# Weights copied first, unneeded waits dropped at the start, and attention score rows in pairs

## The chip, the cores and the metric

The kernel runs on one core of a Trainium2 chip. The metric is the device time of one execution in microseconds (us); the figure for a kernel is the median of its runs. The core has a matrix engine (TensorE, PE in the profile, with its weight loads as PEld), a vector engine (DVE), a scalar engine (ACT), GpSimd (POOL) and a queue engine (SP) that issues most transfers. Each takes its instructions strictly in the order in which the program lists them, so an instruction that waits holds back all that stand behind it on its engine.

## The reference, cut to what matters

```python
def layer(x):                      # x: 4 batches x 512 tokens x 256
    x = x + 0.5 * ffn(layernorm(x))
    x = x + attention(layernorm(x))
    return x + 0.5 * ffn(layernorm(x))

def ffn(x):                        # 8 experts, each 256 -> 256 -> 256, all computed
    w = golden_weights(x @ Wr / temperature)        # routing weights, 8 per token
    h = silu(x @ Wg[e]) * (x @ Wu[e])               # for every expert e
    return sum_e w[e] * (h @ Wd[e])

def attention(x):                  # 16 heads of 16, causal
    q, k, v = x @ Wq.T + bq, x @ Wk.T + bk, x @ Wv.T + bv
    return softmax(causal(q @ k.T / 4)) @ v @ Wo.T + bo
```

## The kernel before, in words

**Work.** The two feed-forward passes are eight blocks (2 passes times 4 batches of 512 tokens). A block is 16 chunks: 8 experts times two halves of the hidden width. A chunk `n` has gate products (`g`), up products (`u`), 12 matmuls of 512 columns together, and down products (`d`), 12 matmuls of 256 columns. Every factor is kept as a high and a low part (`_hi`, `_lo`), so each product is three matmuls: high by high, high by low, low by high. Between `u` and `d` a chunk goes through a chain: ACT takes the tanh of the gate (L1047), DVE makes silu and multiplies by up (L1281, L1289), POOL multiplies by the routing weights (L1440), ACT takes the high part (L1055), POOL the low part (L1444).

**Attention.** For each batch there are four groups of four heads. A group's scores are computed twice, from bf16 parts of queries and keys that are stacked along the 96 or 98 contracted rows: once to find each row's maximum (`max`, L924, read by DVE, L1346) and once, transposed, for the exponential (`exp`, L940, read by ACT, L1107). Each of the two passes has ten "rows" per group. A row here fills one 512-column bank of PSUM: it is one matmul of 512 columns, two of 256, or one of 128 and one of 384 (the lists `LAYOUT` and `MAX_ROWS`). Sixteen groups with two passes of ten rows make 320 rows. They are laid among the `g`, `u` and `d` matmuls of the feed-forward blocks.

**Order.** A program on the host writes the order of every engine. `schedule()` gives each item a target place; class `Plan` goes through time with assumed lengths and picks, among the items whose needs are met, the one with the lowest rank. It also hands out the six PSUM banks `ra0` to `ra5`: gate and up products may hold three at a time (five at the start), all else four. The numbers in it (`Q1`, `DOWN0`, the lengths in `add(...)`) only set the order; on the chip semaphores decide when an instruction starts.

**Start.** SP issues the first rows of `x`, then the weights of experts 0, 1 and 2 into three stages; ACT issues the rest of `x`, the routing weights and small vectors. DVE computes mean and variance of the first 512 tokens (L1253 to L1206) and normalises three quarters of them (L1210); ACT normalises the last quarter (item `ln 0 1`, L967). PE transposes both halves of 256 tokens (items `xt 0 0` and `xt 0 1`, L777), ACT evicts each (L1017). The first four matmuls (L810: gate and up, high by high) wait for both halves. Items of the start that the change touches:

- `small` (L976 to L981): ACT waits for `Wr`, for the temperature and for all eight constants of POOL, copies `wr`, and issues two transfers that put the constant −1 into two rows of `k_st`. It stands ahead of `sg 0` (L986), the copy of expert 0's gate and up weights to their high parts.
- `warm` (L880 to L882): 13 products of the identity with itself, whose results nobody reads. They wait for the first rows of `x`:

```python
pe.wait_ge(x_in[0], 16)
for _ in range(WARM):
    mm(ra[0][:, 0:P], ident[:, :], ident[:, :], start=True, stop=True)
```

## Time and profile before

| what | value |
|---|---|
| median of three runs | 739.26 us (738.22, 739.33, 739.26) |
| the profiled execution, whole | 738.23 us |
| its span, first to last instruction | 736.5 us |
| PE busy | 727.9 us, 99% |
| DVE, POOL, ACT busy | 470.9, 418.0, 348.2 us |
| granted TensorE clock | 1.000 as mean over the span |
| transfers | 90.46 MB, 123 GB/s as mean |

The profiled execution lasts 1.7 us longer than its span; the rest lies around the first and the last instruction. Matmuls overlap in a pipeline, so the "us" of a row of matmuls is longer than the distance at which they follow each other: where they run back to back, it is the distance from end to end that PE's time is made of.

### The profile page before, as it was taken

To read this page: it belongs to the slowest core of one execution; us is meant where nothing else is said; L and a number is where in the kernel's file an instruction comes from. 1 tells how busy PE (TensorE), PEld (TensorE's weight loads), DVE (VectorE), ACT (ScalarE), POOL (GpSimd) and SP (SyncE) were. 2 spreads that over 40 slices of the span, in tenths; PEclk is the share of its full clock that TensorE was granted. 3 is DMA by queue.
4 is the path that set the end of the run, shared out by engine and by line. 5 is a ranking of instruction groups with operands and counts; after the bars stand their busy time and mean duration, and the time that the engine had idled before them with its cause. 6 is when DMAs were issued, how large, how long until landed. Compare 5 with 4: busy or idle time off the path is not lost.

```text
span 736.5 us, 13733 instructions
## 1 busy us (share of the span) xinstructions
PE 727.9 (99%) x4698; PEld 587.6 (80%) x4698; DVE 470.9 (64%) x1308; ACT 348.2 (47%) x661; POOL 418.0 (57%) x497
## 2 busy tenths in 40 slices
PE   7999999999999999999999999999999999999998
PEld 6888889877788777777778778777777778888887
DVE  5977966975566757797548657855658534563333
ACT  5447346244475543755435557345454543323222
POOL 3598494454763545845445843464564565656663
PEclk9999999999999999999999999999999999999999
DMA  9464323634233643134542433634322233224321
GB/s 282 142 211 162 116 99 114 190 115 144 75 112 113 169 137 121 59 115 128 172 144 65 138 98 115 178 103 151 103 76 98 89 115 108 80 73 132 119 95 57
DMA packets 69877, 90.46 MB, mean 123 GB/s; under 512 B 13232, under 2 KB 49456, under 8 KB 69808
## 3 DMA queue, kind: packets, MB, share of 16 engines
q1 hardware_dynamic: 67344, 89.01, 39.0%
q10 hardware_dynamic: 2464, 0.58, 0.4%
q8 instruction: 37, 0.61, 0.3%
q14 instruction: 32, 0.26, 0.1%
HBM read 72.36 MB, written 17.04 MB: 121 GB/s over the span
## 4 chain that ended last, share of the span: by engine, by line
PE 97%; DVE 1%; DMA 1%; ACT 1%; issue 0%; ACTq 0%; DVEq 0%
PE ra L816 16%; PE ra L818 16%; PE ra L817 16%; PE dn L841 8%; PE dn L842 8%; PE dn L843 8%; PE ra L924 5%; PE ra L940 5%; PE ra L952 5%; PE ra L777 2%; PE ra L900 1%; PE ra L901 1%; PE ra L902 1%; PE ra L872 1%; PE ra L915 1%; PE ra L913 1%
## 5 line engine op out<-in xcount | busy, mean ns | idle before, releaser
L1440 POOL TENSOR_TENSOR hid<-hid,wb 128x512 f32<-128x512 f32 x124 | 162.8, 1314 | 145.9 <-DVE hid L1289 135.8
L816 PE MATMUL ra<-xt_hi,wgu_hi 128*128 128x512 f32 x508 | 224.3, 442 | 0.3 <-DVE hid_b L1289 0.3
L1444 POOL TENSOR_TENSOR ht_lo<-hid,ht_hi 128x512 fp32r<-128x512 f32 x124 | 161.8, 1307 | 108.1 <-ACT ht_hi L1055 107.7
L818 PE MATMUL ra<-xt_lo,wgu_hi 128*128 128x512 f32 x508 | 200.4, 395 | 0.0
L817 PE MATMUL ra<-xt_hi,wgu_lo 128*128 128x512 f32 x508 | 200.3, 394 | 0.0
L1281 DVE SCALAR_TENSOR_TENSOR hid<-hid,ra 128x512 f32<-128x512 f32 x125 | 85.7, 685 | 112.6 <-ACT hid L1047 111.8
L841 PE MATMUL dn<-wd,ht_hi 128*128 128x256 f32 x496 | 156.3, 315 | 0.0
L1346 DVE CUSTOM_DVE_ANT_0 junk<-ra,mask 128x128 bf16<-128x128 f32 (+3 forms) x256 | 115.5, 486 | 61.7 <-PE ra L924 58.5
L1055 ACT ACTIVATE ht_hi<-hid 128x512 fp32r<-128x512 f32 x124 | 77.9, 628 | 133.3 <-POOL hid L1440 113.2
L842 PE MATMUL dn<-wd,ht_hi 128*128 128x256 f32 x496 | 139.1, 280 | 0.0
L843 PE MATMUL dn<-wd,ht_lo 128*128 128x256 f32 x496 | 139.1, 280 | 0.0
L1107 ACT ACTIVATE probs<-ra 128x512 f32<-128x512 f32 x160 | 94.1, 597 | 66.5 <-PE ra L940 65.9
L818 PEld LDWEIGHTS ra<-xt_lo,wgu_hi 128*128 128x128 f32 x508 | 95.4, 188 | 23.3
L816 PEld LDWEIGHTS ra<-xt_hi,wgu_hi 128*128 128x128 f32 x508 | 96.2, 189 | 15.7 <-issue 1.8
L1047 ACT ACTIVATE hid<-ra 128x512 f32<-128x512 f32 x125 | 74.5, 596 | 70.3 <-PE ra L818 64.0
L817 PEld LDWEIGHTS ra<-xt_hi,wgu_lo 128*128 128x128 f32 x508 | 96.2, 189 | 12.2
L1289 DVE TENSOR_TENSOR hid<-hid,ra 128x512 f32<-128x512 f32 x124 | 85.0, 686 | 31.3 <-PE ra L818 28.1
L841 PEld LDWEIGHTS dn<-wd,ht_hi 128*128 128x128 f32 x496 | 93.9, 189 | 5.7 <-issue 0.8
L842 PEld LDWEIGHTS dn<-wd,ht_hi 128*128 128x128 f32 x496 | 93.7, 189 | 4.2
L843 PEld LDWEIGHTS dn<-wd,ht_lo 128*128 128x128 f32 x496 | 93.5, 189 | 0.0
L924 PE MATMUL ra<-k_st,q_st 96*128 96x128 bf16 (+3 forms) x256 | 60.6, 305 | 0.0
L940 PE MATMUL ra<-q_st,k_st 98*128 98x512 bf16 (+3 forms) x256 | 60.0, 304 | 0.0
(176 smaller groups left out, 823.2 us busy)
## 6 DMA issues: line engine op xcount, KB each, us to landing
wd<-wd_parts SPq DMA_DIRECT2D x56, 512.0 KB, 3.7
wb<-wts_rows SPq DMA_DIRECT2D x63, 256.0 KB, 4.0
qk_parts<-parts SPq DMA_DIRECT2D x32, 192.0 KB, 2.2
q_st<-qk_parts SPq DMA_DIRECT2D x96, 64.0 KB, 2.3
k_st<-qk_parts SPq DMA_DIRECT2D x96, 64.0 KB, 2.3
wd_parts<-wd SPq DMA_DIRECT2D x8, 512.0 KB, 4.3
ctx_rows<-cx SPq DMA_DIRECT2D x16, 256.0 KB, 2.8
stage<-in_Wg SPq DMA_DIRECT2D x8, 256.0 KB, 5.5
```

Of the source, the lines that this page charges most:

```text
L816: mm(b_, w_hi, xt_hi[q % 2][:, c, :], start=c == 0, stop=False)
L817: mm(b_, w_lo, xt_hi[q % 2][:, c, :], start=False, stop=False)
L818: last = mm(b_, w_hi, xt_lo[q % 2][:, c, :], start=False, stop=c == KT - 1)
L841: mm(b_, h_hi, w_hi, start=k == 0 and (i % 2 == 0 or apart), stop=False, skip_group_check=True)
L842: mm(b_, h_hi, w_lo, start=False, stop=False, skip_group_check=True)
L843: last = mm(b_, h_lo, w_hi, start=False, stop=k == CB - 1, skip_group_check=True)
L924: last = mm(o[:, c:c + (i + 1) * P], q_st[0:KROWS, G % NST, hh, i * P:(i + 1) * P], k_st[0:KROWS, G % NST, hh, 0:(i + 1) * P], start=True, ...
L940: last = mm(o[:, c:c + T - j * P], k_st[0:SROWS, G % NST, hh, j * P:(j + 1) * P], q_st[0:SROWS, G % NST, hh, j * P:T], start=True, stop=True)
L1107: nc.scalar.activation(probs[:, r // PB, r % PB, :], o[:, :], ACT.Exp, scale=HD ** -0.5).then_inc(freed, 1)
L1346: ins = nc.vector.tensor_tensor_reduce(out=junk[:, k % NJUNK, c:c + w], in0=o[:, c:c + w], in1=mask[:, T - w:T], scale=1.0, scalar=-3.0e38 ...
L1440: nc.gpsimd.tensor_tensor(tb, tb, wb[m % NWB][:, :], ALU.mult).then_inc(hw_done, 1)
L1444: nc.gpsimd.tensor_tensor(ht_lo[n % NHT][:, :], hidden(n)[:, :], f32(ht_hi[n % NHT][:, :]), ALU.subtract).then_inc(lo_done, 1)
```

## The change

Five edits, and new numbers in the tables.

1. On ACT `sg 0` now stands ahead of `ln 0 1`, and `small` behind it. The two transfers of −1 leave ACT: they become an item `minus` on SP, behind the loads of `x`. On DVE the low part of expert 0's first half (`sg 0`) stands ahead of `small`.
2. The identity products no longer wait for `x`, but for the identity alone, and there are 19 instead of 13.
3. The first four matmuls are split by tokens: four of 256 columns wait for the first half of `xt_hi`, four more (`second`) for the second half.
4. In the planner a `max` or `exp` row with an even number takes two banks' worth of room, and the next item of PE is then the odd row behind it.
5. Normalisations `aln b 1` are bound to follow `aln b 0`.

```diff
-WARM = 13
+WARM = 19
-Q1 = 8.36
-DOWN0, DOWN1 = 3.45, 0.86
+Q1 = 9.16
+DOWN0, DOWN1 = 3.19, 0.87
-    put(-9.47, ("small",))
+    put(-9.3, ("small",))
+    put(1.6, ("minus",))
...
-                if in_use[side] >= (NG_FIRST if first else NG if side == "g" else NA):
+                wanted = 2 if o["pair"] else 1
+                if in_use[side] + wanted > (NG_FIRST if first else NG if side == "g" else NA):
                     return None
...
-                times = [(earliest(k), k) for k in open_[e]]
+                times = [(earliest(k), k) for k in open_[e] if e != "pe" or second in (None, k)]
...
+            if e == "pe":
+                second = o["pair"]
...
-            add("pe", ("g", 0, 0), 0.47, ("act", "xt", 0, 0), ("act", "xt", 0, 1), ("act", "sg", 0), takes=("g", 0))
-            add("pe", ("u", 0, 0), 0.47, takes=("u", 0), then=[("pe", "g", 0, 0)])
+            add("pe", ("g", 0, 0), 0.24, ("act", "xt", 0, 0), ("act", "sg", 0), takes=("g", 0))
+            add("pe", ("u", 0, 0), 0.24, takes=("u", 0), then=[("pe", "g", 0, 0)])
+            add("pe", ("second", "g"), 0.24, ("act", "xt", 0, 1), then=[("pe", "u", 0, 0)])
+            add("pe", ("second", "u"), 0.24, then=[("pe", "second", "g")])
...
-                add("pe", ("max", b, g, r), 0.24, ("sp", "st", b, g), ("pe", "mt") + ago(2) if G >= 2 else None)
+                add("pe", ("max", b, g, r), 0.235, ("sp", "st", b, g), ("pe", "mt") + ago(2) if G >= 2 else None,
+                    pair=("pe", "max", b, g, r + 1) if r % 2 == 0 else None)
...
-                            pe.wait_ge(xhi_done, 2)
+                            pe.wait_ge(xhi_done, 1)
...
-                                    mm(b_, w_hi, xt_hi[0][:, k, :], start=k == 0, stop=False)
+                                    mm(b_[:, 0:HT], w_hi, xt_hi[0][:, k, 0:HT], start=k == 0, stop=False, skip_group_check=True)
...
+                    if kind == "second":
+                        s = it[1] == "u"
+                        if not s:
+                            pe.wait_ge(xhi_done, 2)
+                        for k in range(KT):
+                            mm(rbank((it[1], 0))[:, HT:T], wgu_hi[:, 0, k, s * F:s * F + P], xt_hi[0][:, k, HT:T],
+                               start=False, stop=False, skip_group_check=True)
...
                     if kind == "warm":
-                        pe.wait_ge(x_in[0], 16)
...
-                        for c in range(2):
-                            act.dma_start(k_st[KROWS + c:KROWS + c + 1, :, :, :].rearrange("a s h t -> a (s h t)"),
-                                          minus[48 * c:48 * (c + 1), :]).then_inc(minus_in, 16)
...
+                    if kind == "minus":
+                        sp.wait_ge(consts, CONSTS)
+                        for c in range(2):
+                            sp.dma_start(k_st[KROWS + c:KROWS + c + 1, :, :, :].rearrange("a s h t -> a (s h t)"),
+                                         minus[48 * c:48 * (c + 1), :]).then_inc(minus_in, 16)
```

The start of ACT's list before (`stage` is expert 0's stage in each of these rows up to `wd`, then expert 1's):

```order
L979 ACTIVATE wr<-stage_r 128x144
L981 DMA k_st<-minus 1x48x128 x2
L986 ACTIVATE wgu_hi<-stage_51 128x1024
L967 ACTIVATE xn<-x_res,shift,rstd 128x256
L1017 ACTIVATE xt_hi<-ra 128x2x256 x2
L994 ACTIVATE wd<-stage_51 128x2x256
L986 ACTIVATE wgu_hi<-stage_52 128x1024
L994 ACTIVATE wd<-stage_52 128x2x256
L1023 ACTIVATE xn<-ra 72x512
```

And now, at the same place:

```order
L1001 ACTIVATE wgu_hi<-stage_51 128x1024
L985 ACTIVATE xn<-x_res,shift,rstd 128x256
L997 ACTIVATE wr<-stage_r 128x144
L1032 ACTIVATE xt_hi<-ra 128x2x256 x2
L1009 ACTIVATE wd<-stage_51 128x2x256
L1001 ACTIVATE wgu_hi<-stage_52 128x1024
L1009 ACTIVATE wd<-stage_52 128x2x256
L1038 ACTIVATE xn<-ra 72x512
```

The copy of the weights and the normalisation moved ahead of the copy of `wr`, and no transfer is issued between them any more; from the first eviction of `xt_hi` on the list is the same, up to the place where DVE and POOL begin the routed chunks.

PE's list in the first batch's attention, before: `max` rows (here one of 128 and 384 columns, then one of twice 256) among down products:

```order
L924 MATMUL ra<-k_st,q_st 128x128
L924 MATMUL ra<-k_st,q_st 128x384
L841 MATMUL dn<-wd,ht_hi 128x256
L842 MATMUL dn<-wd,ht_hi 128x256
L843 MATMUL dn<-wd,ht_lo 128x256
L924 MATMUL ra<-k_st,q_st 128x256 x2
L841 MATMUL dn<-wd,ht_hi 128x256
L842 MATMUL dn<-wd,ht_hi 128x256
L843 MATMUL dn<-wd,ht_lo 128x256
L841 MATMUL dn<-wd,ht_hi 128x256
```

And now, near the same place:

```order
L942 MATMUL ra<-k_st,q_st 128x512
L942 MATMUL ra<-k_st,q_st 128x128
L942 MATMUL ra<-k_st,q_st 128x384
L860 MATMUL dn<-wd,ht_hi 128x256
L861 MATMUL dn<-wd,ht_hi 128x256
L862 MATMUL dn<-wd,ht_lo 128x256
L828 MATMUL ra<-xt_hi,wgu_hi 128x512
L829 MATMUL ra<-xt_hi,wgu_lo 128x512
L830 MATMUL ra<-xt_lo,wgu_hi 128x512
L942 MATMUL ra<-k_st,q_st 128x128
L942 MATMUL ra<-k_st,q_st 128x384
L942 MATMUL ra<-k_st,q_st 128x256 x2
```

Two rows now always stand together. Over PE's whole list the 320 rows stood in 257 runs without other matmuls between them, 208 of a single row; now they stand in 149 runs, 138 of two rows and 11 of four. A run that directly follows a matmul of the `g`, `u`, `d`, `x`, `v` or `wo` kind occurred 242 times and now occurs 143 times.

## Rows read from the trace of the kernel before

**Rows 1.** The page: the span, and PE's share of it.

```profile
span 736.5 us, 13733 instructions
...
PE 727.9 (99%) x4698; PEld 587.6 (80%) x4698; DVE 470.9 (64%) x1308; ACT 348.2 (47%) x661; POOL 418.0 (57%) x497
...
PEclk9999999999999999999999999999999999999999
```

**Rows 2.** Waits of PE: engine, line, releaser: us in total, times, longest.

```profile
PE ra L816 <- DVE hid_b L1289: 0.3, 1, 0.3
```

**Rows 3.** Timeline of ACT, the start: start us, us, instruction, [idle before <-releaser].

```profile
7.28 0.32 ACT L979 ACTIVATE wr<-stage_r 128x144 fp32r<-128x144 f32 x1 [1.59 <-DMA temp<-in_temp]
...
8.65 1.06 ACT L986 ACTIVATE wgu_hi<-stage 128x1024 fp32r<-128x1024 f32 x1 [1.04 <-issue]
...
11.00 0.60 ACT L1017 ACTIVATE xt_hi<-ra 128x512 fp32r<-128x512 f32 x1 [0.17 <-PE ra L777]
...
12.97 0.62 ACT L994 ACTIVATE wd<-stage 128x512 fp32r<-128x512 f32 x1
13.82 0.60 ACT L1023 ACTIVATE xn<-ra 72x512 f32<-72x512 f32 x1 [0.23 <-PE ra L872]
14.31 1.05 ACT L986 ACTIVATE wgu_hi<-stage 128x1024 fp32r<-128x1024 f32 x1
15.26 0.59 ACT L1047 ACTIVATE hid_a<-ra 128x512 f32<-128x512 f32 x1
```

**Rows 4.** Timeline of DVE, the start and the first chunks.

```profile
7.94 1.05 DVE L1210 TENSOR_SCALAR xn<-x_res,mv,rstd 128x256 f32<-128x256 f32 x3
...
15.88 0.69 DVE L1281 SCALAR_TENSOR_TENSOR hid_a<-hid_a,ra 128x512 f32<-128x512 f32 x1 [0.65 <-ACT hid_a L1047]
...
23.51 0.68 DVE L1289 TENSOR_TENSOR hid_b<-hid_b,ra 128x512 f32<-128x512 f32 x1
```

**Rows 5.** Timeline of PE and POOL, the start.

```profile
1.22 0.29 POOL L1381 TENSOR_SCALAR_AFFINE_SELECT ident<-ident 128x128 f32<-128x128 f32 x1 [0.23 <-POOL ident L1380]
...
4.12 5.64 PE L882 MATMUL ra<-ident 128*128 128x128 f32 x26 [4.12 <-POOL minus L1389]
...
9.60 1.36 PE L777 MATMUL ra<-ident,xn 128*128 128x128 f32 x8
...
11.65 1.20 PE L810 MATMUL ra<-xt_hi,wgu_hi 128*128 128x512 f32 x4 [0.69 <-ACT xt_hi L1017]
12.69 0.63 PE L872 MATMUL ra<-xt_hi,wr 128*72 128x512 f32 x2
```

**Rows 6.** PE by line and shape from 4 to 9.1 us: busy us, mean ns.

```profile
L882 PE MATMUL ra<-ident 128*128 128x128 f32 x23 | 5.2, 427 | 4.1 <-POOL minus L1389 4.1
```

**Rows 7.** The same view, 22 to 24 us.

```profile
L886 PE MATMUL ra<-ident,wts 128*128 128x128 f32 x8 | 1.1, 274 | 0.0
```

**Rows 8.** SP's issues of transfers, timeline.

```profile
1.78 0.46 SPq L1471 DMA_DIRECT2D stage<-in_Wu  x1
...
4.85 0.94 SPq L1471 DMA_DIRECT2D stage<-in_Wu  x1
```

**Rows 9.** Transfers issued from 1.5 to 2.1 us: KB each, us to landing.

```profile
stage<-in_Wu SPq DMA_DIRECT2D x1, 256.0 KB, 5.0
```

**Rows 10.** The same view, 4.3 to 5.5 us.

```profile
stage<-in_Wu SPq DMA_DIRECT2D x1, 256.0 KB, 7.9
```

**Rows 11.** Timeline of PE, six score rows together and one alone.

```profile
249.19 0.40 PE L818 MATMUL ra<-xt_lo,wgu_hi 128*128 128x512 f32 x1
249.43 0.39 PE L940 MATMUL ra<-q_st,k_st 98*128 98x256 bf16 x2
249.66 1.25 PE L924 MATMUL ra<-k_st,q_st 96*128 96x128 bf16 x8
...
250.98 0.28 PE L843 MATMUL dn<-wd,ht_lo 128*128 128x256 f32 x1
251.10 0.39 PE L924 MATMUL ra<-k_st,q_st 96*128 96x128 bf16 x2
```

**Rows 12.** The chain that ended last, its share by engine.

```profile
PE 97%; DVE 1%; DMA 1%; ACT 1%; issue 0%; ACTq 0%; DVEq 0%
```

More of the change, by code:

```diff
@@ L106, in schedule @@
         put(high[n] + 0.5, ("lo", n))
+    put(-8.06, ("second", "g"))
+    put(-8.05, ("second", "u"))
     for q in range(NBLOCK):
@@ L176, in schedule @@
         meet = [M0 + PERIOD * (b * GR + g) for g in range(GR + 1)]
-        head = meet[0] - (9.86 if b else 8.78)
+        head = meet[0] - (9.88 if b else 8.70)
         s = BATCH + 2 + b
@@ L240, in __init__, with add @@
         self.target, self.ops, self.next = target, {}, {}
-    def add(self, eng, item, length, *needs, port=False, takes=None, frees=None, holds=None, lets=None, kb=0, more=0.0, then=()):
+    def add(self, eng, item, length, *needs, port=False, takes=None, frees=None, holds=None, lets=None, kb=0, more=0.0, then=(), pair=None):
         key = (eng,) + item
         self.ops[key] = dict(eng=eng, item=item, length=length, needs=[n for n in needs if n], port=port, takes=takes, frees=frees,
-                             holds=holds, lets=lets, kb=kb, more=more, then=list(then),
+                             holds=holds, lets=lets, kb=kb, more=more, then=list(then), pair=pair,
                              rank=self.target[item] + FIRST[eng].get(item[0], BEFORE[eng]))
@@ L271, in run @@
         order = {e: [] for e in start}
+        second = None
         def earliest(key):
@@ L388, in plan @@
         add("dve", ("sa", k), 2.2, ("act", "sa", k), port=True)
-    add("act", ("small",), 1.4)
-    add("dve", ("small",), 0.5, ("act", "small"), then=[("dve", "ln", 0, 0)])
-    add("pe", ("warm",), 0.32 * WARM, ("sp", "ldx", 0))
+    add("sp", ("minus",), 1.2, kb=48)
+    add("act", ("small",), 0.35, then=[("act", "ln", 0, 1)])
+    add("dve", ("small",), 0.5, ("act", "small"), then=[("dve", "sg", 0)])
+    add("pe", ("warm",), 0.32 * WARM)
     for n in range(NCH):
@@ L492, in plan @@
         for m in range(2):
-            add("act", ("aln", b, m), 1.0, ("pool", "newton", k, 1), holds=("xn", m))
+            add("act", ("aln", b, m), 1.0, ("pool", "newton", k, 1), holds=("xn", m), then=[("act", "aln", b, 0)] if m else [])
             add("pool", ("xb", b, m), 1.25, ("act", "aln", b, m), port=True)
@@ L527, in plan @@
             for r in range(GB):
-                add("pe", ("exp", b, g, r), row[r % PB], ("act", "mx", b, g))
+                add("pe", ("exp", b, g, r), row[r % PB], ("act", "mx", b, g),
+                    pair=("pe", "exp", b, g, r + 1) if r % 2 == 0 else None)
                 add("act", ("exp", b, g, r), 0.5, ("pe", "exp", b, g, r), ("pe", "pv") + ago(1) if G else None)
@@ L809, in _ @@
                                 if c == 0:
-                                    mm(b_, w_hi, xt_hi[0][:, k, :], start=k == 0, stop=False)
+                                    mm(b_[:, 0:HT], w_hi, xt_hi[0][:, k, 0:HT], start=k == 0, stop=False, skip_group_check=True)
                                 else:
-                                    mm(b_, w_hi, xt_lo[0][:, k, :], start=False, stop=False)
-                                    last = mm(b_, w_lo, xt_hi[0][:, k, :], start=False, stop=k == KT - 1)
+                                    mm(b_, w_hi, xt_lo[0][:, k, :], start=False, stop=False, skip_group_check=True)
+                                    last = mm(b_, w_lo, xt_hi[0][:, k, :], start=False, stop=k == KT - 1, skip_group_check=True)
                         else:
```

14 lines of the change are left out of this document (7 added, 7 removed).

## The prediction

> **What bounds the kernel now.** I read the page first. PE is busy for 727.9 of 736.5 us, and the granted clock is full in all forty slices [rows 1]. The chain that ended last is 97% PE [rows 12]. Then the waits of PE: behind its first matmul there are only two, 0.69 us for the eviction of the second `xt_hi` [rows 5] and 0.3 us for DVE's `hid_b` [rows 2]. From there to the end PE never stands. So time can be gained in two ways only: PE's real work starts earlier, or its matmuls follow each other more closely. A faster ACT or DVE later on gains nothing. A new wait of PE costs its full length, since no slack is left to take it up.
>
> **Start, ACT.** Before, ACT copied `wr` at 7.28, because the temperature had only then landed, then issued the two −1 transfers, and could begin the copy of the gate and up weights only at 8.65, with 1.04 us of "issue" ahead of it [rows 3]. Those weights were there long before: the up weights were issued at 1.78 [rows 8] and landed 5.0 later [rows 9], at 6.8. Now this copy is first: 6.8 to 7.9. ACT's normalisation of the last quarter follows it; it needs DVE's statistics, which end just before DVE normalises at 7.94 [rows 4], so it runs 8.1 to 8.65, and `wr` (0.32) follows to 8.95. ACT is then free when PE's transposes end.
>
> **Start, transposes.** DVE normalises three tiles in 1.05 us from 7.94 [rows 4]; they follow at 0.32, so the second is done at 8.67. PE needs two tiles for the first four transposes. Eight identity products at full clock take 1.05 us with 0.27 for one [rows 7], so they follow at 0.11; four take 3 × 0.11 + 0.27 = 0.60. With 0.1 for the hand-over they end at 9.4, if PE is free. Before they began at 9.60, right behind the identity products [rows 5]. The first eviction then starts at 9.43, the second 0.5 behind it (two of this size follow each other at 14.31 − 13.82 = 0.49 [rows 3]), at 9.93. Before, the second began at 11.00: 1.07 earlier.
>
> **Start, what is late next.** From the second eviction on ACT's list is the same and full. Before, the copy of expert 1's down weights began 1.97 behind it (12.97 − 11.00), and the eviction of the router's products could have followed at +0.5, 13.47, but waited for PE till 13.82 [rows 3]. PE reaches those products now so much earlier that this wait goes too: 9.93 + 1.97 + 0.5 = 12.40. Expert 2's copy follows at +0.49, 12.9, and the first tanh at +0.95 (15.26 − 14.31), 13.85, against 15.26. From this tanh (15.88 on DVE) to `hid_b` at 23.51 [rows 4] DVE works through the router one short step after the other, and PE waits 0.3 for its end [rows 2]. So this chain and not PE sets the time there, and PE gains what the tanh gains: **1.40 us**. Expert 2's up weights land at 4.85 + 7.9 = 12.75 [rows 8, 10], 0.15 ahead of their copy; a gain of more than 1.55 would meet this transfer.
>
> **Start, split products.** Eight matmuls of 256 columns are worth the same columns as four of 512. They let PE begin at 10.1 with the first half. By that PE is at the router's products (12.69 before [rows 5]) about 1.6 earlier. The tanh behind them gains 1.4 only, so the split moves PE's arrival and not the end. I take nothing for it; PE's wait for `hid_b` should grow from 0.3 to about 0.5. The low parts that DVE makes in another order (`sg 0` ahead of `small`) fit between 8.9 and 10.0, where it had an idle piece before: nothing.
>
> **Start, identity products.** They waited for `x` until 4.12 and 26 passes filled PE to 9.6 [rows 5]. The first 23 took 427 ns each in the record [rows 6], against 274 at the higher level [rows 7]; their distance was (5.64 − 0.42)/25 = 0.21 against 0.11. So the engine worked at 1.2 GHz until just before the transposes, after some 5.2 us of work. Now they begin behind the identity's completion at 1.22 + 0.29 = 1.5. Thirty-eight passes: if the level rises again 5.2 us after the start, at 6.8, 25 passes lie before it and 13 × 0.11 behind it, and they end at 8.3, ahead of the transposes. If it rises at 9.3 whatever PE does, they end at 1.6 + 36 × 0.21 + 0.2 = 9.4: the first transposes then end at 10.05, and the gain of the start falls to about 0.7. I take the first: nothing for the rise itself, but it clears PE in time.
>
> The Trainium skill ("TensorE: Matmul & The Clock Gate", Part 1) says that the moment of the rise does not count from the kernel's first matmul and differs between runs of one kernel. The trace, one execution, has it once and can't show that. By this rule some runs of the kernel before had their rise after 9.6 and transposed at the lower level, and the new one has it behind it in nearly every run; the difference of medians would then be larger than the sum below, by up to the 1.0 us that the median lies above the profiled run.
>
> **Other moves at the start.** The −1 transfers are issued by SP (0.65 each there, as on ACT's queue) behind the loads of `x`, which end at about 10.4; SP's next item waits for DVE's low part of the down weights, later than 11.7. Nothing.
>
> **Score rows.** A score row behind a matmul of another kind takes longer than one behind a score row. Six rows together: from the end of the product before (249.19 + 0.40 = 249.59) to the end of the last (249.66 + 1.25 = 250.91) are 1.32. One alone: from 251.26 to 251.49 are 0.23 [rows 11]. So the five further rows take (1.32 − 0.233)/5 = 0.217 each, 16 ns less. The last digit leaves room: 10 to 20 ns. The first score row of a run pays them, and such runs behind a matmul of the other kind fall from 242 to 143: 99 × 16 ns = **1.58 us** (1.0 to 2.0). All of it is PE's own time, so it reaches the end. The price is that two banks must be free at once and that the second row can't be put off. Score rows are evicted in about 0.5 us each, and four banks are theirs: two pairs. If the planner's lengths hold, PE doesn't wait; where a bank comes late, PE stands, up to 0.5 each time. Bounds for this: 0 to 2.5 (sixteen groups with ten pairs, one pair in 32 late by a whole row); I take 0, as the present order has no such wait in 320 rows. The new numbers in the tables and the bound between two normalisations only choose among orders that hold the same matmuls; 0, from −0.2 (there is no more idle time to take than a few tenths) to +1.
>
> **Sum.** 738.23 (the profiled execution, 1.7 more than its span) − 1.40 − 1.58 = 735.25; with a tenth for small new waits **735.4**. That is the time of a run like the profiled one, which is the fastest of three; their median is 1.03 higher, 739.26. Where that distance stays in the new kernel, the median comes at 736.4. Against the median of before the forecast is 0.52% faster.
>
> **Rivals.** (a) *Pairs cost part of what they save.* PE waits for the second bank of a pair now and then. For it: ACT and DVE need about 0.5 for a row that PE makes in 0.22, and a pair comes at once. Against it: no wait in the present order. With three to five waits of 0.4 the time is 736.6 to 737.4. (b) *The clock rises at its own time*, PE is not clear at 8.7, and the start gives 0.7: 736.1. (c) *More than the sum*: the rise of the clock was late in most runs before and PE's rows lose a little more at the borders than I read: 734.6. (d) *Slower.* The pairs hold two of the six banks longer, gate and up products wait for theirs, and the chain of a chunk (tanh to low part, over ACT, DVE and POOL) comes late at the down products. One such wait is about a row's eviction and the queue behind it, 0.6. It decides from five waits on, when the 2.98 of the sum is eaten; one in each of the first ten groups gives 738.23 − 2.98 + 6 = 741.2. Against it: DVE is 64% busy, ACT 47%, POOL 57% [rows 1]. (e) *The change doesn't do what it says at the start*: another transfer holds the copy of the weights beyond 8.6, the start gives nothing, 736.8.
>
> **How the numbers follow.** Forecast 0.60 (734.9 to 736.4), (a) 0.15, (b) 0.06, (c) 0.08, (d) 0.06, (e) 0.05. A measurement of this kernel can tell 0.2%, 1.5 us. Below 737.8 lie the forecast, (b), (c), (e) and nearly all of (a): faster 0.90. Within 0.2%: the rest of (a), a little of (d), 0.06. Slower: 0.04. The range that leaves out a tenth on each side is 734.4 to 737.3.
>
> **What would show each step.** In the new profile: the weights' copy on ACT starts at 6.8; the second eviction of `xt_hi` at 9.9; the first tanh at 13.85; the wait for `hid_b` is 0.4 to 0.6. The identity products start at 1.6 and end before 8.7. PE's waits behind 25 us are still few and sum to less than 0.5. Two score rows behind a product take 0.45. If the tanh is earlier by 1.4 and the span isn't shorter by 3, the pairs failed, and PE's waits will name a bank's evictor (L1107's or L1346's successors). If the pairs' runs are as counted and two rows take 0.47, the 16 ns were misread.

## The result: 0.23% faster, where 0.52% was forecast

The changed kernel takes 736.88 us (median of nine runs, 735.84 to 737.51), the kernel before beside it 738.85 (nine runs). The ratio is 0.9977, 95% interval 0.9969 to 0.9986. A second set of ten runs gave 0.9978 (0.9970 to 0.9987). The profiled execution took 736.52 us against 738.23: 1.71 us gained, where the sum said 2.83 (738.23 − 735.4). So the sign was right and the size was not. Part of that lies in how the 0.52% was formed: it sets the time of a run like the profiled one, 735.4, against the median of three runs, 739.26. Profiled against profiled, the sum is 0.38%, and 1.71 us, or 0.23%, came of it. As a median the prediction named 736.4; it is 736.88.

The page of the changed kernel answers [rows 1, 12] so:

```profile
span 734.8 us, 13763 instructions
...
PE 728.4 (99%) x4714; PEld 592.2 (81%) x4714; DVE 468.0 (64%) x1308; ACT 340.9 (46%) x661; POOL 417.5 (57%) x497
...
PE 91%; DVE 5%; issue 1%; ACT 1%; DMA 0%; POOL 0%; DVEq 0%; ACTq 0%
```

PE is as busy as before, but the chain that ended last now leaves it for 9% of the span instead of 3%. Something behind the start must hold PE. (The share tells where the last long wait lies and not what it costs: from 49.8 us back to the start this chain runs mostly over DVE and ACT.) PE's waits name it (columns as in [rows 2]):

```profile
PE dn L860 <- POOL ht_lo L1459: 0.6, 1, 0.6
PE ra L828 <- DVE hid_b L1304: 0.3, 1, 0.3
PE ra L822 <- ACT xt_hi L1032: 0.3, 1, 0.3
PE ra L942 <- DVE hid L1296: 0.2, 1, 0.2
```

The two in the middle answer waits of before [rows 2, 5], the first and the last are new. (Ahead of these stands the wait for the identity, 1.57 us, shown below.)

**The start.** The timeline of ACT in the changed kernel, against [rows 3]:

```profile
6.75 1.06 ACT L1001 ACTIVATE wgu_hi<-stage 128x1024 fp32r<-128x1024 f32 x1 [1.12 <-DMA stage<-in_Wu]
...
9.55 1.09 ACT L1032 ACTIVATE xt_hi<-ra 128x512 fp32r<-128x512 f32 x2 [0.55 <-PE ra L789]
...
12.51 0.59 ACT L1038 ACTIVATE xn<-ra 72x512 f32<-72x512 f32 x1
...
13.94 0.59 ACT L1062 ACTIVATE hid_a<-ra 128x512 f32<-128x512 f32 x1
```

And that of PE, against [rows 5]:

```profile
1.57 7.20 PE L900 MATMUL ra<-ident 128*128 128x128 f32 x38 [1.57 <-POOL ident L1396]
8.85 1.09 PE L789 MATMUL ra<-ident,xn 128*128 128x128 f32 x8
...
22.92 0.50 PE L828 MATMUL ra<-xt_hi,wgu_hi 128*128 128x512 f32 x1 [0.32 <-DVE hid_b L1304]
```

The weights' copy starts at 6.75 (forecast 6.8), the first tanh at 13.94 (forecast 13.85, before 15.26 [rows 3]). The matmul that waits for `hid_b` is this one in the kernel before:

```profile
24.25 0.50 PE L816 MATMUL ra<-xt_hi,wgu_hi 128*128 128x512 f32 x1 [0.30 <-DVE hid_b L1289]
```

It starts 1.33 us earlier in the changed kernel (forecast 1.40).

**Where the rest went.** I took, for each pair of neighbouring matmuls, the distance between their ends and compared it with the usual one of their kinds (233 ns for a full fp32r product behind another, and so on). What is above is a wait, with the slower first matmul behind it. The last matmul ends 1.70 us earlier. Of this, 1.33 come from the start, so the rest of the kernel gained only 0.37. Behind 30 us the kernel before has three waits of PE, together 0.34 (at 108.2, 109.5 and 302.3 us). The changed one has four: 0.90 at 49.2, 0.12 at 265.3, 0.37 at 316.3 and 0.16 at 361.5, together 1.54. That is 1.20 more, and 0.37 + 1.20 = 1.57 is what is left for the rows in pairs, as forecast (1.58).

**The wait at 49 us.** The chain of waits in the changed kernel (start us, us, what) leads there over DVE and POOL:

```profile
43.08 2.31 DVE wgu_lo L1235
...
46.78 1.30 POOL hid L1455
48.08 1.70 POOL ht_lo L1459
49.83 0.39 PE dn L860
```

POOL's `ht_lo` takes 1.70 there, and 1.30 in most other places; DVE's low part of the weights 2.31, and 1.22 at 22.78 us, where it starts ahead of POOL. The timelines of both engines in the changed kernel show why. First DVE, then POOL:

```profile
22.78 1.22 DVE L1235 TENSOR_TENSOR wgu_lo<-stage,wgu_hi 128x1024 fp32r<-128x1024 f32 x1
...
39.45 1.25 DVE L1276 TENSOR_SCALAR rstd<-var 128x12 int32<-128x12 int32 x1
...
41.93 1.22 DVE L1244 TENSOR_TENSOR wd<-stage,wd 128x512 fp32r<-128x512 f32 x1
43.08 2.31 DVE L1235 TENSOR_TENSOR wgu_lo<-stage,wgu_hi 128x1024 fp32r<-128x1024 f32 x1
45.31 0.67 DVE L1296 SCALAR_TENSOR_TENSOR hid<-hid,ra 128x512 f32<-128x512 f32 x1
...
47.94 0.69 DVE L1244 TENSOR_TENSOR wd<-stage,wd 128x512 fp32r<-128x512 f32 x1
...
23.27 1.89 POOL L1455 TENSOR_TENSOR hid_a<-hid_a,wb 128x512 f32<-128x512 f32 x1 [8.31 <-ACT wb L1056]
...
39.38 1.30 POOL L1459 TENSOR_TENSOR ht_lo<-hid,ht_hi 128x512 fp32r<-128x512 f32 x1 [0.27 <-ACT ht_hi L1070]
41.30 1.30 POOL L1459 TENSOR_TENSOR ht_lo<-hid,ht_hi 128x512 fp32r<-128x512 f32 x1 [0.63 <-ACT ht_hi L1070]
42.56 1.74 POOL L1455 TENSOR_TENSOR hid<-hid,wb 128x512 f32<-128x512 f32 x1
```

DVE's operation on 12 columns begins 0.07 behind POOL's and ends with it, at 40.7: 1.25 us for what takes 0.17 alone. `wd` begins while POOL works until 42.60, and ends 0.55 behind that. POOL's next one is held in its turn (1.74 instead of 1.30), and the low part of the weights ends 1.09 behind POOL's end at 44.30. At 48 us it is the other way round: DVE's `wd` starts first at 47.94, and POOL's `ht_lo` takes 1.70. So it is at 22.78: DVE keeps its 1.22, and POOL's product behind it takes 1.89. In these rows whoever starts second stands until the first is done. DVE's operations that read PSUM (`hid<-hid,ra`) are held nowhere: none of the 257 in this trace takes more than 0.69. The Trainium skill ("SBUF — State Buffer", "SBUF: two separate sides") calls the port pair that VectorE and GpSimd share an exclusive lock: the one that starts first keeps it for its whole instruction, and DVE asks for it in its two-port modes and, against a GpSimd operation that reads SBUF, with two inputs from SBUF. The rows agree: it costs 1.08 us on the smallest operation and 1.09 on the largest.

**The wait at 316 us.** PE in the changed kernel, and DVE beside it:

```profile
315.86 0.40 PE L942 MATMUL ra<-k_st,q_st 96*128 96x128 bf16 x2
316.45 0.39 PE L942 MATMUL ra<-k_st,q_st 96*128 96x128 bf16 x2 [0.19 <-DVE hid L1296]
...
315.70 0.69 DVE L1296 SCALAR_TENSOR_TENSOR hid<-hid,ra 128x512 f32<-128x512 f32 x1
```

This is the pair's price as the prediction described it: the second row of a pair wants a bank that DVE is still reading (`hid` is read until 316.39, and the row starts at 316.45).

### The profile page after: what moved, and what is told of

It is laid out like the page before. It is cut to its first block, busy times and chain, and to the rows that moved or that the text cites. A ratio compares the mean times of both kernels' runs of the same rounds, so it can differ in the third digit from the quotient of the medians.

```text
span 734.8 us, 13763 instructions
## 1 busy us (share of the span) xinstructions
PE 728.4 (99%) x4714; PEld 592.2 (81%) x4714; DVE 468.0 (64%) x1308; ACT 340.9 (46%) x661; POOL 417.5 (57%) x497
## 4 chain that ended last, share of the span: by engine, by line
PE 91%; DVE 5%; issue 1%; ACT 1%; DMA 0%; POOL 0%; DVEq 0%; ACTq 0%
PE ra L828 15%; PE ra L830 15%; PE ra L829 15%; PE dn L860 8%; PE dn L861 8%; PE dn L862 8%; PE ra L970 5%; PE ra L958 5%; PE ra L942 5%; PE ra L789 2%; PE ra L931 1%; PE ra L932 1%; PE ra L933 1%; PE ra L918 1%; PE ra L920 1%
## 5 line engine op out<-in xcount | busy, mean ns | idle before, releaser
L828 PE MATMUL ra<-xt_hi,wgu_hi 128*128 128x512 f32 x508 | 216.2, 426 | 0.3 <-DVE hid_b L1304 0.3
L860 PE MATMUL dn<-wd,ht_hi 128*128 128x256 f32 x496 | 149.3, 301 | 0.6 <-POOL ht_lo L1459 0.6
L861 PE MATMUL dn<-wd,ht_hi 128*128 128x256 f32 x496 | 139.2, 281 | 0.0
L1361 DVE CUSTOM_DVE_ANT_0 junk<-ra,mask 128x128 bf16<-128x128 f32 (+3 forms) x256 | 112.5, 484 | 26.7 <-PE ra L942 26.3
L1122 ACT ACTIVATE probs<-ra 128x512 f32<-128x512 f32 x160 | 88.2, 597 | 51.6 <-PE ra L958 51.3
L1409 POOL TENSOR_SCALAR_AFFINE_SELECT probs<-probs 128x640 f32<-128x640 f32 (+2 forms) x96 | 44.4, 496 | 17.0 <-ACT probs L1122 17.0
L942 PE MATMUL ra<-k_st,q_st 96*128 96x128 bf16 (+3 forms) x256 | 48.2, 303 | 0.2 <-DVE hid L1296 0.2
```

Of the source, the lines that this page charges most:

```text
L828: mm(b_, w_hi, xt_hi[q % 2][:, c, :], start=c == 0, stop=False)
L860: mm(b_, h_hi, w_hi, start=k == 0 and (i % 2 == 0 or apart), stop=False, skip_group_check=True)
L861: mm(b_, h_hi, w_lo, start=False, stop=False, skip_group_check=True)
L942: last = mm(o[:, c:c + (i + 1) * P], q_st[0:KROWS, G % NST, hh, i * P:(i + 1) * P], k_st[0:KROWS, G % NST, hh, 0:(i + 1) * P], start=True, ...
L1122: nc.scalar.activation(probs[:, r // PB, r % PB, :], o[:, :], ACT.Exp, scale=HD ** -0.5).then_inc(freed, 1)
L1361: ins = nc.vector.tensor_tensor_reduce(out=junk[:, k % NJUNK, c:c + w], in0=o[:, c:c + w], in1=mask[:, T - w:T], scale=1.0, scalar=-3.0e38 ...
```

## The experiments

Twelve runs. All ratios are to the kernel before on the same chip. "Span", "first tanh" and "waits" are of one profiled execution each; "all spans" is the median over all executions of the kernel. For the kernel before that median is 736.65 beside the first group (after_again, a, b, c), 736.4 beside the second (e, s, g, f) and 736.7 beside the third (before_again, s2, h, k). "Waits behind 30 us" are taken as above, by the distances of ends.

| kernel | median us (runs) | ratio, interval | span | all spans | first tanh | waits behind 30 us |
|---|---|---|---|---|---|---|
| before, again | 738.45 (11) | 1.0006, 0.9997 to 1.0015 | 736.5 | 736.7 | 15.03 | 0.51 |
| changed, again | 736.70 (10) | 0.9978, 0.9970 to 0.9987 | 735.1 | 734.9 | 14.08 | 1.7 |
| a: start alone, old numbers | 745.14 (5) | 1.0098, 1.0084 to 1.0111 | 744.7 | 743.4 | 14.63 | 6.9 and a slow stretch |
| b: pairs alone | 738.26 (12) | 1.0000, 0.9990 to 1.0009 | 735.1 | 736.55 | 14.54 | 1.3 |
| c: changed, old numbers | 746.19 (4) | 1.0105, 1.0092 to 1.0118 | 744.6 | 744.15 | 14.57 | 8.3 and a slow stretch |
| e: changed, single rows | 738.08 (11) | 0.9996, 0.9988 to 1.0005 | 735.7 | 735.8 | 13.93 | 0.71 |
| s: start in nearly the old order | 738.26 (11) | 0.9998, 0.9990 to 1.0007 | 735.9 | 735.8 | 14.65 | 0.29 |
| s2: start in the old order | 737.69 (11) | 0.9992, 0.9983 to 1.0001 | 735.5 | 735.5 | 13.92 | 0.66 |
| g: identity products late | 738.18 (12) | 0.9999, 0.9990 to 1.0007 | 737.2 | 736.45 | 14.05 | 3.5 |
| f: no halves | 736.33 (10) | 0.9977, 0.9968 to 0.9985 | 734.3 | 734.5 | 14.40 | 0.5 |
| h: changed, two moves | 736.17 (11) | 0.9974, 0.9966 to 0.9983 | 735.0 | 734.3 | 14.11 | 1.5 |
| k: no halves, one move | 736.76 (11) | 0.9980, 0.9971 to 0.9989 | 734.2 | 734.7 | 14.34 | 0.5 |

### First group: start alone, pairs alone, old numbers, the changed kernel again

`a_start_only`: the changed kernel with single score rows, the planner's old numbers and without edit 5. `b_pairs_only`: the kernel before with the planner's pairs and edit 5. `c_after_old_tables`: the changed kernel with the old numbers. All three are planned anew.

```diff
--- changed kernel, as edited for c (and a)
-Q1 = 9.16
-DOWN0, DOWN1 = 3.19, 0.87
+Q1 = 8.36
+DOWN0, DOWN1 = 3.45, 0.86
-(-9.46, -8.8, 0.67, 3.13, 5.47, 7.6, 8.85, 11.24)
+(-9.46, -8.8, 0.67, 3.18, 5.47, 7.6, 9.16, 11.24)
...
--- for a, besides
-                    pair=("pe", "exp", b, g, r + 1) if r % 2 == 0 else None)
```

> The edits of the start alone (weights copied first, constant transfers on SP, identity products at once, split products), with single score rows and every number of the tables as before. Runs of score rows behind another product: 243. Theory (the start's 1.3 us reach the end, and the waits of PE behind 25 us come from the new order, pairs or tables): span 1.3 below the kernel before, PE's waits behind 25 us as few as before (0.3 to 0.4 us together beyond the wait for hid_b), ratio about 0.9982. Rival (an earlier start by itself makes waits, because transfers and POOL's work do not come earlier by as much): a wait of 0.5 us or more between 25 and 60 us, span 0.4 to 0.9 below before.

> The pairs of score rows alone; start and every number of the tables as before. Runs of score rows behind another product: 144. Theory (16 ns each, and 98 of them gone, are 1.57 us of PE's own time; some come back as waits for a second bank): PE's distances by kind as in the changed kernel, waits in the attention of 0.5 to 1 us, span 0.6 to 1.1 below before, no wait of PE between 25 and 60 us beyond hid_b. Rival (the new numbers of the tables are what keeps pairs free of waits): waits of over 1.5 us, span equal to before or above.

> The changed kernel with the old numbers in the tables (Q1, DOWN0, DOWN1, places of the weights' copies, of blocks 2, 5 and 6, and of the attention's head). Theory (the 0.9 us wait at 49.8 us, a down product for POOL's low part, comes from DOWN0 and Q1): this wait is gone or under 0.3, the rest as in the changed kernel, span 0.5 to 0.9 below that of the changed kernel. Rival (the tables were fitted to the pairs): the wait at 49.8 is gone but others of over 1 us stand in the attention, span at or above the changed kernel's.

> The changed kernel once more. Theory (waits of PE come from the order of the lists and are the same in every execution): the waits at 49.8, 265, 316 and 361 us are there again within 0.1 us each. Rival (they hang on when DVE and POOL meet at their shared work, and move from run to run): the same order has waits in other places, and the span differs by 0.3 us or more from 734.8.

Measured: a and c are 1% slower than the kernel before, b is level with it, and the changed kernel repeats itself. Nothing had prepared me for a and c. In both, PE stands once for long. The waits of a, then POOL and SP, and the stretch from 93 to 99 us (us, PE, PEld, DVE, ACT and POOL busy, granted clock, DMA share, GB/s):

```profile
PE dn L858 <- POOL ht_lo L1457: 5.0, 2, 4.7
...
92.36 1.26 POOL L1453 TENSOR_TENSOR hid<-hid,wb 128x512 f32<-128x512 f32 x1 [8.97 <-DMA wb<-wts_rows]
...
86.04 0.40 SPq L1518 DMA_DIRECT2D wts_rows<-wt  x1
88.29 0.35 SPq L1525 DMA_DIRECT2D wb<-wts_rows  x1
...
93.00:99.00 6.00, 4.09 (x16) 3.80 (x17) 1.38 (x2) 0.63 (x1) 4.32 (x4) 0.50 0.07 22
```

The expert weights of a block go through DRAM: `wt` is stored to `wts_rows` and read back as `wb`, POOL multiplies by `wb`, and the down products need POOL. In a, POOL starts with `wb` at 92.36, while PE stands from 90.2 to 94.9. The same two issues and POOL's first product behind them in the kernel before:

```profile
84.53 0.34 SPq L1500 DMA_DIRECT2D wts_rows<-wt  x1
...
85.97 2.52 SPq L1507 DMA_DIRECT2D wb<-wts_rows  x2
...
90.13 1.29 POOL L1440 TENSOR_TENSOR hid<-hid,wb 128x512 f32<-128x512 f32 x1 [2.04 <-DMA wb<-wts_rows]
```

And in the changed kernel, where POOL starts as late as in a (92.64) and PE still doesn't stand, since its order has other products there:

```profile
87.99 0.33 SPq L1520 DMA_DIRECT2D wts_rows<-wt  x1
89.42 0.81 SPq L1527 DMA_DIRECT2D wb<-wts_rows  x2
...
92.64 2.55 POOL L1455 TENSOR_TENSOR hid<-hid,wb 128x512 f32<-128x512 f32 x2 [2.31 <-DMA wb<-wts_rows]
```

The long wait costs 5.12 us in a and 5.67 in c. It has a second price: while PE stands the granted clock falls to half (0.50 in the row above, 1.2 instead of 2.4 GHz), and it is there from 92.8 to 99.6 us. A full product then takes 194 ns more, and together they cost about 2 us (an estimate: the products follow each other at 427 instead of 233 ns from 94.9 to 99.6). So the new numbers, to which I gave 0, are what keeps the start and the pairs, planned together, from being a loss: c and the changed kernel differ in them alone, by 746.19 against 736.70, 9.5 us. They don't make this chain shorter, as POOL's start at 92.64 shows. They put PE's other work where the chain over DRAM is still under way.

In c another thing was late besides. The copy of the first weights on ACT starts only at 8.30, because their transfer took 6.5 us from issue to landing and not 4.9, and the first tanh is 0.63 later than in the changed kernel. In the other ten traces of the new start this copy begins between 6.48 and 6.95.

b has the pairs' saving in its trace (its part behind the start is 0.68 shorter), and the same two waits that the changed kernel has at 316.4 (0.35) and 361.7 (0.16). Neither is there in e, s or s2, which have single rows. So about 0.5 us of waits belong to the pairs themselves. But this trace is of the fastest of b's twelve executions, with a span 1.4 below their median, and half of that is its start: the first tanh stands at 14.53, against 15.26 and 15.03 in the two traces of the kernel before, which starts in the same way.

Against the expectations: for a, neither theory nor rival had a loss. b has waits of 1.3 where 0.5 to 1 was expected. In c the wait at 49 us is gone, as its theory said, and larger ones came, as its rival said. The changed kernel, run again, has its waits in the same places and sizes (0.90, 0.16, 0.36, 0.16), as its theory said.

### Second group: the start in the old order, no pairs, late identity products, no halves

`s_start_in_old_order`: the kernel before with the start's edits written in by hand behind its own plan. The plan took the length of the identity products from their new number, so that it wasn't quite the old one. `e_after_no_pairs`: the changed kernel, new numbers, single rows. `g_old_warm`: the changed kernel and its order, but 13 instead of 19 steps of identity products, behind `x`. `f_no_split`: the changed kernel and its order, first products whole.

```diff
--- e
-                    pair=("pe", "max", b, g, r + 1) if r % 2 == 0 else None)
-                    pair=("pe", "exp", b, g, r + 1) if r % 2 == 0 else None)
--- g
-WARM = 19
+WARM = 13
                     if kind == "warm":
+                        pe.wait_ge(x_in[0], 16)
--- f
-mm(b_[:, 0:HT], w_hi, xt_hi[0][:, k, 0:HT], start=k == 0, ...)
+mm(b_, w_hi, xt_hi[0][:, k, :], start=k == 0, ...)
-                            pe.wait_ge(xhi_done, 1)
+                            pe.wait_ge(xhi_done, 2)
```

> The kernel before with its order item by item, and only the start changed in place: weights copied ahead of the router's weights on ACT, the constant transfers on SP behind the loads of x, 19 identity products without a wait, first products by halves. No pairs, no planning anew. Theory (the start's gain goes through to the end where the order is kept, since all chains come earlier together; the 5 us wait near 90 us comes from an order planned with a start that is too optimistic about the router of the second block): span 1.2 to 1.4 below the kernel before, no wait of over 0.4 us behind 30 us, ratio 0.998. Rival (PE's lead alone makes it, whatever the order: transfers of weights and the router's chain don't come earlier): a wait of 1 us or more near 90 us or before, and a span less than 0.6 below.

> The changed kernel with single score rows, planned anew with the new numbers. Runs of score rows behind another product: 246 against 143. Theory (a pair's row saves 16 ns, some 0.7 us come back as waits for banks): PE's own time up by 103 x 16 ns = 1.65 us, the waits at 316 and 361 us gone, the wait of 0.9 at 49 us still there, span 0.8 to 1.2 above the changed kernel (about 736.0). Rival (the new numbers were fitted to pairs): other waits of over 1 us come up, span over 737.

> The changed kernel with the identity products as before: 13 of them, behind the first rows of x. Order otherwise the same. Theory (the identity products matter by the moment at which the clock rises: where it rises late, the transposes are late or slow): first tanh 0 to 0.8 us later than in the changed kernel depending on the execution, median 0.3 to 0.8 above the changed kernel's 736.8. Rival (the transposes wait for DVE's normalised tiles in any case): first tanh within 0.1 us of the changed kernel's, same time.

> The changed kernel with the first four products whole (512 columns, behind both halves of the transposed tokens). Order otherwise the same. Theory (the tanh chain on ACT and DVE sets this stretch, not PE): the router's products up to 0.5 us later, the first tanh and the end within 0.1 us of the changed kernel's unless ACT then waits for the router's products. Rival (ACT's eviction of the router's products waits for PE again): first tanh 0.2 to 0.5 us later, and the span with it.

e against the changed kernel prices the pairs in the new order: 0.9996 against 0.9977, some 1.4 us by medians and 0.9 by the spans, of the 1.58 that the distances save. Without them there is no wait at 49 us either.

f has its first tanh 0.47 later and the same median, with a span that is 0.5 shorter. Its ACT shows what the halves do:

```profile
9.67 1.09 ACT L1032 ACTIVATE xt_hi<-ra 128x512 fp32r<-128x512 f32 x2 [0.55 <-PE ra L789]
...
12.96 0.59 ACT L1038 ACTIVATE xn<-ra 72x512 f32<-72x512 f32 x1 [0.23 <-PE ra L891]
13.46 1.05 ACT L1001 ACTIVATE wgu_hi<-stage 128x1024 fp32r<-128x1024 f32 x1
14.40 0.58 ACT L1062 ACTIVATE hid_a<-ra 128x512 f32<-128x512 f32 x1
```

With whole products the router's products are late and ACT waits 0.23 for them. The halves do bring this tanh forward, by about 0.35 when the 0.12 by which the transposes were later here are taken off. But what they bring at the start the wait at 49 us takes back. In f the same instructions of DVE and POOL, in the same order, meet differently. DVE of f, then POOL:

```profile
38.43 1.13 DVE L1275 TENSOR_SCALAR var<-mv 128x12 f32<-128x12 f32 x1
39.59 0.17 DVE L1276 TENSOR_SCALAR rstd<-var 128x12 int32<-128x12 int32 x1
...
41.25 0.69 DVE L1244 TENSOR_TENSOR wd<-stage,wd 128x512 fp32r<-128x512 f32 x1 [0.18 <-ACT wd L1009]
42.72 1.48 DVE L1235 TENSOR_TENSOR wgu_lo<-stage,wgu_hi 128x1024 fp32r<-128x1024 f32 x1 [0.78 <-ACT wgu_hi L1001]
44.12 0.68 DVE L1296 SCALAR_TENSOR_TENSOR hid<-hid,ra 128x512 f32<-128x512 f32 x1
...
46.85 1.29 POOL L1459 TENSOR_TENSOR ht_lo<-hid,ht_hi 128x512 fp32r<-128x512 f32 x1
```

Here too one operation on 12 columns is held (`var`, 1.13 instead of 0.17), but POOL ends the operation that holds it at 39.5 and not at 40.7, and `wd` then keeps its 0.69. DVE's `hid` starts at 44.12 instead of 45.31, POOL's `ht_lo` at 46.85 instead of 48.08, and PE, which reaches the down product at 49.50, doesn't wait. So the wait at 49 us is not the start's gain meeting a transfer or a bank. As the two traces read, it is the way in which DVE and POOL hold each other, and some tenths of a microsecond decide it; no run has kept POOL away from DVE there to show it by itself.

g is the sharpest case of that. The order is the changed kernel's, the first tanh is 0.12 later, and the kernel is 0.2% slower: its waits behind 30 us are 3.5 us. (Its twelve spans lie between 735.2 and 737.7, and the profiled one has 737.2, so not all of them can have all these waits.) At 98 us PE waits for POOL's `ht_lo`, and POOL for `wb`. SP's issues in g, POOL, and PE's waits:

```profile
88.23 0.33 SPq L1521 DMA_DIRECT2D wts_rows<-wt  x1
90.95 0.81 SPq L1528 DMA_DIRECT2D wb<-wts_rows  x2
...
94.26 2.55 POOL L1456 TENSOR_TENSOR hid<-hid,wb 128x512 f32<-128x512 f32 x2 [3.69 <-DMA wb<-wts_rows]
...
PE dn L860 <- POOL ht_lo L1460: 1.0, 2, 0.7
```

From the store's issue to that of the reading transfer, which waits for the store, there are 2.7 us here and 1.4 in the changed kernel. This turns 0.2 us of lateness into 1.6. What made the store take longer, and how the late identity products lead to it, I can't tell from these runs. g's wait of 0.89 before 283.1 us is for DVE's `ct_lo`, and there DVE and POOL meet again: it begins at 281.72, while POOL's `ht_lo` runs from 281.15 to 282.44, and takes 1.27 us, where the changed kernel has 0.75.

s: ACT in this kernel has the weights' copy ahead of the router's eviction, and it waits for its transfer:

```profile
13.20 1.06 ACT L999 ACTIVATE wgu_hi<-stage 128x1024 fp32r<-128x1024 f32 x1 [0.64 <-DMA stage<-in_Wu]
14.17 0.57 ACT L1036 ACTIVATE xn<-ra 72x512 f32<-72x512 f32 x1
```

So it measures another thing than was meant: half of the start's gain hangs on the copy of expert 2's weights, which waits for its transfer [rows 10], standing behind that eviction in ACT's list. In a the order is right, but the copy waits 0.39 us for the same transfer, and its first tanh is late too. The run was made again as s2.

Against the expectations: e has the price and the waits that were expected, but for the wait at 49 us, which was to stay. In f the tanh came later, as the rival said, and the span came shorter, which neither said. g is 1.3 us above 736.88, where 0.3 to 0.8 was expected.

### Third group: the old order rightly, two moves, the kernel before again

`s2_start_in_old_order`: as s, planned with the old length, so that every order but the start's is the old one. `h_two_moves`: in the changed kernel's PE order one up product goes ahead of the down product that waits at 49 us, and one down product ahead of the pair at 316 us. `k_no_split_one_move`: f with the second move.

```diff
--- s2, against s
-add("pe", ("warm",), 0.32 * WARM
+add("pe", ("warm",), 0.32 * 13
--- h
+        ahead(PE_ORDER, ("u", 9, 1), ("d", 6, 0))
+        ahead(PE_ORDER, ("d", 52, 0), ("max", 1, 3, 0))
--- k, against f
+        ahead(PE_ORDER, ("d", 52, 0), ("max", 1, 3, 0))
```

> The start's edits in place in the kernel before, now with the planner's length for the identity products held at its old value: in the run before this one (s_start_in_old_order) that length followed WARM and moved expert 2's copy ahead of the eviction of the router's products, so its order was not the old one. Single score rows. Theory (with the old order every chain comes earlier together): first tanh at 13.9, span 1.1 to 1.3 below the kernel before (735.3), no wait over 0.3 us behind 30 us. Rival (PE's lead meets work on DVE and POOL that now overlaps in another way): first tanh at 13.9, but new waits of 0.5 us or more between 30 and 110 us, span 735.8 or more.

> The changed kernel with two items of PE's list moved: the second up product of chunk 9 ahead of the down products of chunk 6 (the wait of 0.9 at 49.2 us), and the first down product of chunk 52 ahead of a pair of maximum rows (the wait of 0.36 at 316 us). Nothing else moves. Theory (these waits are plain losses of the order, PE's time behind them is its own): the first wait falls to 0.2, the second to under 0.1, span 0.9 to 1.1 below the changed kernel (733.8). Rival (the chain behind them sets the pace, a wait filled comes back at the next down product): waits of the same sum a little later, span within 0.3 of 734.8.

> The variant with whole first products (f_no_split), with the move at 316 us alone. Its first tanh is 0.47 us later than in the changed kernel and it has no wait at 49 us. Theory (a wait at 49 us appears or not by how the work of DVE and POOL overlaps, which half a microsecond of the start decides): again no wait at 49 us, none at 316, span 0.3 to 0.4 below f_no_split (733.9 to 734.0). Rival (f_no_split was a chance execution): a wait of 0.9 at 49 us again, span 734.8 or more.

> The kernel before once more. Theory (its start hangs on the moment of the clock's rise and on the landing of the first transfers, the rest is fixed): first tanh between 14.5 and 15.3, the span 736.5 less what the tanh is earlier, the two small waits at 108 and 109 us there again. Rival (the start is the same each time and the rest varies): first tanh 15.26 again within 0.1, the span differing by waits behind 30 us.

s2 is the price of the start with the order held: the first tanh at 13.92, the wait for `hid_b` over 1.32 earlier, and the span 1.0 shorter. The rest is in waits, above all a new 0.37 at 267 us. By medians it is 0.9992, an interval that just holds 1, and by the medians of all spans 1.2 us. Start alone about 0.6 to 1.2 us, pairs alone nothing that their times can show, both with new numbers 1.7: the parts may well not add up, as each comes with its own set of small waits, but the intervals, 0.1% to either side, are too wide to show it.

h has no wait at 49 us any more, and PE's waits name another:

```profile
PE ra L965 <- DMA q_st<-mp: 0.9, 2, 0.5
```

Two waits for the query rows' transfer, 0.53 at 239 and 0.56 at 265 us, take the place of the 0.90. The wait at 317 is 0.27 (and so it is in k), so one product ahead of a pair gives the bank 0.1 us and not 0.37. Of the 1.1 us expected from the two moves, the median shows perhaps 0.3 to 0.5 (0.9974 against 0.9977 and 0.9978), which is within the intervals. By the medians of all spans h lies 2.4 us below the kernel before and the changed kernel 1.75, so the two moves may be worth 0.6. k doesn't better f. None of the twelve beats the changed kernel by what its time can tell.

Against the expectations: s2 has its tanh as expected, a span 0.2 above the expected 735.3 and one wait over 0.3. For h the rival came nearer: waits of like sum in other places. k has no wait at 49 us, as its theory said, but gains 0.1 us on f and not 0.3 to 0.4. The kernel before has its tanh at 15.03, in the expected range, but its span stayed at 736.5: the 0.2 us went into a new wait of 0.21 at 97 us.

## Why the prediction was wrong in size

- **Start, ACT and transposes: right as steps; the size is partly luck.** Copy 6.75 (6.8), first eviction 9.55 (9.43), first tanh 13.94 (13.85), end of the wait for `hid_b` 1.33 earlier (1.40). But the gain is counted from one trace with a late start. The matmul behind `hid_b` starts at 24.25 there, at 24.02 in before_again and at 23.52 in b, whose start is the same; against 22.92 these are gains of 1.33, 1.10 and 0.60.
- **Start, split products: the step was wrong, without effect on the sum.** I said that they move PE's arrival only. By f they carry about 0.35 us of the tanh's gain. The end has nothing of it, since f has no wait at 49 us. PE reached the router's products 1.41 earlier and not 1.6, and its wait for `hid_b` stayed at 0.32, where it was to grow to about 0.5.
- **Start, identity products: the path held, "nothing" as their price did not.** They end at 8.8, just ahead of the transposes, and were to end at 8.3: the clock rose at 7.2 and not at 6.8. Over the traces of fourteen executions it rose between 4.8 (h) and 9.4 (before), and 3.1 (b) to 6.1 us (s) behind PE's first matmul; among those that start at 1.57 with the same products, 3.2 to 6.1. That the moment differs between runs, as the Trainium skill ("TensorE: Matmul & The Clock Gate", Part 1) has it, is borne out. The larger difference of medians that I derived from it didn't come: before lay 0.6 above its profiled execution, the changed kernel 0.4. Yet g, which differs from the changed kernel in these products alone, has a median about 1.5 us above it (0.9999 against 0.9978), as much as single rows cost in e. Its spans, 735.2 to 737.7, spread wider than the 733.9 to 735.8 of the changed kernel's nineteen. One trace of g doesn't show how the products bring this about: its first tanh is only 0.12 later.
- **Score rows: right in themselves.** 1.57 is what is left when the other terms are taken off, against 1.58. The distances themselves say the same: a row behind a row takes 216 ns, behind a product 233, and 99 × 17 = 1.68.
- **The base of the percentage.** 735.4 is a profiled execution and 739.26 a median of three; the 1.03 us between that median and its profiled run stand in the 0.52% as if they were gained. With nine runs the median of the kernel before is 738.85, and beside the experiments 738.15 to 738.44. These 1.03 of the 3.86 us in the forecast belong to no step of the mechanism.
- **The failed step is the term "with a tenth for small new waits"**, which was made of two zeros: 0 for the banks of the pairs and 0 for the new numbers and the new order. I took 0.1; the waits are 1.20 us more than the old: about 0.5 from the pairs (316 and 361 us), 0.90 at 49 us from DVE and POOL holding each other and 0.12 at 265, less the 0.34 of before, which are gone. I had bounds for this (up to 2.5 and up to 1) and took the end that the present order showed. That order had no such wait in 320 rows. But a new plan redraws every meeting of two engines, and PE stands nearly nowhere only as long as each chain arrives in time. A plan is made with fixed lengths, while DVE's 12 columns take 0.17 or 1.25 us.
- **That the new numbers "only choose among orders that hold the same matmuls"** was true and no ground for a price of 0: its bounds, −0.2 to +1, were too narrow by far. For the start and pairs together the old numbers cost 9.5 us (c).
- **Rivals.** (a) foresaw the size, 736.6 to 737.4 with three to five waits of 0.4. Its waits are there in number, but only a third of their time is the pairs' second bank. (b), the clock at its own time, didn't hold up the transposes: in the ten traces with the early products these end between 7.6 and 9.0, and the transposes begin between 8.8 and 9.0. (c), more than the sum, didn't come. (d) didn't come in the changed kernel, but its kind did, in a and c and over a chain that I hadn't looked at: router weights through DRAM. (e) fell with the copy at 6.75, though in c's trace a late transfer held the same copy until 8.30.

With the measured terms the sum is 738.23 − 1.33 − 1.57 + 1.20 = 736.53, the profiled execution to 0.01 (the rows' term being what is left, this must come out).

## What to carry to other kernels

When PE is 99% busy and its order was fitted until nothing waits, the present lack of waits is a property of that one plan and no evidence for the next: price any new plan with the waits of some alternative plans, here 0.3 to 3.5 us over ten kernels and 7 to 8 in two more, and ask of a table of numbers which long chain it keeps clear of PE. Edits of such a kernel are measured together with their plan; their single effects (−0.08% and 0.00% here) need not add to the whole (−0.23%). A gain worked out from one trace is set against the time of that same execution: the old start alone varies by 0.7 us between traces. And a short operation on DVE is only short while POOL is not in the middle of one of its own.

## What the runs showed of the hardware that I had not expected

- DVE and POOL hold each other for the rest of an instruction: 0.17 became 1.25 us for 12 columns, 1.22 became 2.31 for 1024, and POOL's 1.30 became 1.70 to 1.89 in the rows shown.
- A wait of PE of 5 us in the middle of the kernel was followed by 6.8 us at half the granted clock, from 92.8 to 99.6 us in a. The wait of 1.3 us at 581 us in c had no such consequence.
- A reading transfer that waits for a small store to DRAM was issued 1.4 us behind the store in one kernel and 2.7 in another with the same order.
- The time around the span isn't constant, and it goes with the identity products. Where they wait for `x` (the kernel before, b and g), each of 124 executions lasts 1.68 to 1.81 us longer than its span. Where they start at once, 42 of 93 last more than 1.85 longer, up to 3.43 (h has 738.30 against a span of 735.0 in its profiled execution). g differs from the changed kernel in this edit alone: none of its twelve is among them, and seven of the changed kernel's nineteen are. So the early start, which shortens the spans, gives part of it back outside them, 0.19 us as a mean over those nineteen. How it does so stays open.
